# A CIN tower: a step runs layers 1 and 2 of one block, and block 0's tiles are placed by TensorE

## The diff under test

A step now has layer 1 and then layer 2 of the same block; there are 8 steps, all with 16 items of the same kinds. Layer 0 of the next block stands between the two layers. Since layer 2 of a block is now made in its own step, the `xrep` buffer of block n is free when items of step n - 2 are made. Items of kind P go from 70 to 64, of kind F from 26 to 32, of kind D they stay 32. A gather takes four samples of all 32 fields, so that a partition holds 128 elements that lie side by side in `x_rows`. Block 0's `x4` and `z0` no longer go through `x_rows`: its rows are cut in two fp32r parts, spread by a mask over the columns, and TensorE puts them on their partitions with selection matrices. The weights of the cut items are loaded in two parts.

```diff
-STEPS = BLOCKS + 1
+STEPS = BLOCKS
 TOK = ROWS * EMBED
-GROUPS = P // ROWS
-GATHERS = FIELDS // GROUPS
+GROUPS = P // FIELDS
+GATHERS = ROWS // GROUPS
+WIDE = GATHERS * EMBED
...
-LATE_STEPS = 3
-KIND_FIRST = "FFPDPFPD" + "PDPFPDPF"
-KIND_MIDDLE = "PDPFPDPF" + "PDPFPDPF"
-KIND_LATE = "PDPPFPDP" + "PDPPPDPF"
-KIND_LAST = "PDPFPDPF" + "PDPPDPPF"
-KIND = [KIND_FIRST] + [KIND_MIDDLE] * (STEPS - 2 - LATE_STEPS) + [KIND_LATE] * LATE_STEPS + [KIND_LAST]
+KIND = ["PFPDPPDF" + "FPDPPDPF"] * STEPS
...
+ACT_SQ = 1
 ACT_LAYER2 = 3
-ACT_SQ = 0
-ACT_X4 = 1
-ACT_LAYER0 = 9
-ACT_LAYER1 = 12
-DVE_SUM01 = 5
-DVE_SUM2 = 6
-DVE_SQ = 1
-DVE_Z0 = 3
+ACT_X4 = 4
+ACT_LAYER1 = 7
+ACT_LAYER0 = 10
+DVE_SQ = 2
+DVE_SUM2 = 5
+DVE_Z0 = 7
+DVE_SUM01 = 12
 SQ_AFTER = 2
-PE_LAYER0 = 5
-GATHER_AHEAD = 3
-GATHER_AT = (1, 3, 5, 7, 9, 11, 13, 15)
+PE_LAYER0 = 7
+GATHER_NEAR = (1, 3, 6, 7)
+GATHER_FAR = (8, 10, 13, 15)
 WARM = 6
-PE_TOP1 = 10
+PE_TOP1 = 14
...
-        h0 = psum[:, 3, :]
-        h1 = [psum[:, 4, :], psum[:, 5, :]]
+        h0, h1 = psum[:, 3, :], psum[:, 4, :]
+        x4_psum = psum[:, 5, :]
         z_psum = psum[:, 6:8, :]
-        top1_acc = [psum[:, bank, 0:CORE_ROWS] for bank in (0, 1, 3, 4)]
-        top2_acc = [psum[:, bank, 0:CORE_ROWS] for bank in (5, 6)]
+        z0_placed = [psum[:, bank, :] for bank in (6, 7, 1, 2)]
+        select = z_hi[:, 0, :, :].rearrange("p m t -> p (m t)")[:, 0:KT0 * P].rearrange("p (s m) -> p s m", m=P)
+        spread_hi, spread_lo = z_hi[:, 1, 0, :], z_hi[:, 1, 1, :]
+        emb_hi, emb_lo = z_hi[:, 2, 0, 0:WIDE], z_hi[:, 2, 0, WIDE:2 * WIDE]
...
+        def after(it, lag):
+            return L1_END if it <= L1_END < it + lag else it + lag
+        def lows_after(b, it, lag, kind):
+            due = [(s, j) for s in (b - 1, b) for j in ALL if of_kind(s, j, kind)
+                   and min(s * N_ITEMS + after(j, lag), STEPS * N_ITEMS - 1) == b * N_ITEMS + it]
+            return due
...
             def store_x(n):
                 sp.wait_ge(gathered[n], 16 * GATHERS)
-                for first, fields in ((0, FIELDS), (FIELDS, SHIFTS)):
-                    cs = fields // GROUPS
-                    lane = bass.AP(tensor=x_rows.tensor, offset=x_rows[n, first:first + 1, :].offset,
-                                   ap=[[EMBED, P], [GROUPS * TOK, cs], [1, EMBED]])
-                    sp.dma_start(lane, emb[:, n, 0:cs * EMBED].rearrange("p (c e) -> p c e", c=cs)
-                                 ).then_inc(x_stored[n], 16)
+                sp.dma_start(x_rows[n, 0:FIELDS, :].rearrange("f (r t) -> (f r) t", r=GROUPS), emb[:, n, :]
+                             ).then_inc(x_stored[n], 16)
+                if n:
+                    sp.dma_start(x_rows[n, FIELDS:ROWS_KEPT, :].rearrange("f (r t) -> (f r) t", r=GROUPS),
+                                 emb[0:SHIFTS * GROUPS, n, :]).then_inc(x_stored[n], 16)
             def load_x4(n):
                 sp.wait_ge(x_stored[n], 32)
-                wait(sp, x4_ready, n)
+                if n == 1:
+                    sp.wait_ge(zsq_ready, 1)
+                    sp.wait_ge(z0_ready, KT0 - 1)
+                else:
+                    sp.wait_ge(x4_ready, n)
                 sp.dma_start(x4[:, :], x_rows[n, 0:FIELDS, :].unsqueeze(1).broadcast_to([FIELDS, PER, TOK])
                              ).then_inc(x4_loaded, 16)
             def load_z0(n):
-                wait(sp, l0_done, n)
+                sp.wait_ge(l0_done, n)
...
             def load_rep(n, g):
                 if n >= 2:
-                    sp.wait_ge(z_ready, items_until(n - 1, ITEMS.index((2, 2 * g + 1))))
+                    sp.wait_ge(z_ready, items_until(n - 2, ITEMS.index((2, 2 * g + 1))))
...
-            load_x4(0)
-            for j in range(KT0 - 1):
-                load_z0_tile(0, j)
+            sp.wait_ge(x_stored[0], 16)
             for g in range(KT // 4):
                 load_rep(0, g)
             store_x(1)
@@ -325,17 +321,14 @@
             sp.wait_ge(w_lo_ready, 2)
             sp.wait_ge(w0_summed, 1)
-            for b in range(BLOCKS - 1):
-                if b == 0:
-                    for g in range(KT // 4):
-                        load_rep(1, g)
-                if b + 2 < BLOCKS:
-                    store_x(b + 2)
-                    load_x4(b + 2)
-                    load_z0(b + 2)
-                if b:
-                    for g in range(KT // 4):
-                        load_rep(b + 1, g)
+            for g in range(KT // 4):
+                load_rep(1, g)
+            for n in range(2, BLOCKS):
+                store_x(n)
+                load_x4(n)
+                load_z0(n)
+                for g in range(KT // 4):
+                    load_rep(n, g)
...
-            for n in range(GATHER_AHEAD):
+            for n in range(2):
                 for c in range(GATHERS):
                     gather(n, c)
+            for c in range(len(GATHER_FAR)):
+                gather(2, c)
             for b in range(STEPS):
                 for it in ALL:
-                    for c in range(GATHERS):
-                        if it == GATHER_AT[c] and b + GATHER_AHEAD < BLOCKS:
-                            gather(b + GATHER_AHEAD, c)
+                    if it in GATHER_NEAR and b + 2 < BLOCKS:
+                        gather(b + 2, len(GATHER_FAR) + GATHER_NEAR.index(it))
+                    if it in GATHER_FAR and b + 3 < BLOCKS:
+                        gather(b + 3, GATHER_FAR.index(it))
...
+            def place_fields():
+                tiles = [(x4_psum, 0)] + [(bank, 1 + j) for j, bank in enumerate(z0_placed)]
+                pe.wait_ge(select_ready, 1)
+                pe.wait_ge(spread_ready, 1)
+                for bank, s in tiles[0:2]:
+                    pe.matmul(bank, select[:, s, :], spread_hi, start=True, stop=False)
+                pe.wait_ge(spread_ready, 2)
+                for bank, s in tiles[0:2]:
+                    mm = pe.matmul(bank, select[:, s, :], spread_lo, start=False, stop=True)
+                    mm.then_inc(tile_placed if s else x4_placed, 1)
+                for bank, s in tiles[2:]:
+                    pe.matmul(bank, select[:, s, :], spread_hi, start=True, stop=False)
+                    pe.matmul(bank, select[:, s, :], spread_lo, start=False, stop=True).then_inc(tile_placed, 1)
...
-            pe.wait_ge(x_stored[0], 32)
             for _ in range(WARM):
-                pe.matmul(acc1, w0_sb[:, 0, :], w0_sb[:, 0:4, :].rearrange("p k c -> p (k c)"), start=True, stop=True)
+                pe.matmul(acc0, w0_sb[:, 0, :], w0_sb[:, 0:4, :].rearrange("p k c -> p (k c)"), start=True, stop=True)
+            place_fields()
...
+            def cut_rows():
+                act.wait_ge(gathered[0], 16 * GATHERS)
+                act.activation(emb_hi, emb[:, 0, :], ACT.Copy).then_inc(emb_cut, 1)
+                act.wait_ge(x4_placed, 1)
+                act.activation(x4[:, :], x4_psum, ACT.Copy).then_inc(x4_ready, 1)
             def take_squares(n):
-                act.wait_ge(x4_loaded, 16 * (n + 1))
-                wait(act, l0_done, n)
+                if n:
+                    act.wait_ge(x4_loaded, 16 * n)
+                    act.wait_ge(l0_done, n)
+                else:
+                    act.wait_ge(x4_ready, 1)
                 act.activation(zsq_cut[:, :], x4[:, :], ACT.Square)
-                wait(act, y0_ready, n)
-                act.activation(sq_bank(n), x4[:, :], ACT.Square).then_inc(zsq_ready, 1)
+                act.activation(x4_psum, x4[:, :], ACT.Square).then_inc(zsq_ready, 1)
...
-                if n >= 2:
+                if n:
                     act.wait_ge(z_ready, items_until(n - 1, L2_END))
-                relu(h1[n % 2][0:HALF, :], acc1[0:HALF, :], bias_sb[0:HALF, 3:4])
-                relu(h1[n % 2][HALF:P, :], acc1[0:HALF, :], bias_sb[0:HALF, 3:4]).then_inc(h1_ready, 1)
+                relu(h1[0:HALF, :], acc1[0:HALF, :], bias_sb[0:HALF, 3:4])
+                relu(h1[HALF:P, :], acc1[0:HALF, :], bias_sb[0:HALF, 3:4]).then_inc(h1_ready, 1)
                 relu(y01[HALF:P, n % 2, :], acc1[HALF:P, :], bias_sb[HALF:P, 2:3]).then_inc(y1_ready, 1)
...
-            act.dma_start(w_staged, w_cut, max_dma_last_dim=1024).then_inc(w_loaded, 16)
+            act.dma_start(w_staged[:, w_parts[0], :, :], w_cut[:, w_parts[0], :, :], max_dma_last_dim=1024
+                          ).then_inc(w_loaded[0], 16)
             act.dma_start(w_full[:, :, :, :], w_whole, max_dma_last_dim=1024).then_inc(w_whole_loaded, 16)
+            act.dma_start(w_staged[:, w_parts[1], :, :], w_cut[:, w_parts[1], :, :], max_dma_last_dim=1024
+                          ).then_inc(w_loaded[1], 16)
+            act.wait_ge(bias_loaded, 16)
+            fields = bias_sb[:, SEL_AT:SEL_AT + FIELDS].unsqueeze(2).broadcast_to([P, FIELDS, PER])
+            act.activation(select[:, 0, :].rearrange("p (f i) -> p f i", i=PER), fields, ACT.Copy)
+            for j in range(KT0 - 1):
```

(110 more changed lines are left out.)

60 lines of the change are left out of this document (22 added, 38 removed).

## What the kernel has to compute

```python
# e: [2048, 32 fields, 16], one embedding row for each sample and field
def _cin_forward(x, Ws, bs):
    x0, h, xs = x, x, []
    for i in range(3):
        z = (x0[:, :, None, :] * h[:, None, :, :]).reshape(B, F * G, E)
        y = relu(einsum('oc,bce->boe', Ws[i], z) + bs[i])   # 128 outputs
        if i != 2:
            x_keep, h = y[:, :64], y[:, 64:]
        else:
            x_keep, h = y, y
        xs.append(x_keep)
    return sum(concatenate(xs, axis=1), axis=2)
z = _cin_forward(e)
h = concatenate([z, dense_ctx], axis=1)                     # 256 + 16
h = maximum(h @ W_top1 + b_top1, 0)
h = maximum(h @ W_top2 + b_top2, 0)
y = h @ W_top3
```

## The kernel as it stood

| | |
|---|---|
| time, median of 3 runs | 336.4 us (334.82 to 336.76) |
| the profiled execution | 334.66 us; span of its slowest core 332.9 us (the 8 cores 321.1 to 332.9) |
| PE busy | 258.5 us (78%), 844 instructions |
| PE weight load busy | 163.3 us (49%) |
| VectorE busy | 223.3 us (67%), 200 instructions |
| ScalarE busy | 162.9 us (49%) |
| GpSimd busy | 231.3 us (69%), 139 instructions |
| DMA | 50.30 MB, mean 151 GB/s |

### Profiler output for the unedited kernel

The page is one execution under the profiler, slowest core; times in us unless marked ns, Lnnn a source line. Parts: engine busy times, 40 slices in busy tenths (PEclk is TensorE's granted clock), DMA queues, the critical chain, the costliest instruction groups (busy, mean ns, idle before and its releaser), DMA issues.

```text
span 332.9 us, 2683 instructions; the slowest of 8 cores (321.1 to 332.9 us)
## 1 busy us (share of the span) xinstructions
PE 258.5 (78%) x844; PEld 163.3 (49%) x844; DVE 223.3 (67%) x200; ACT 162.9 (49%) x193; POOL 231.3 (69%) x139
## 2 busy tenths in 40 slices
PE   0057534592999889968997899899979897985987
PEld 0023212351657446734674466557636674654555
DVE  0143303933996799679968997899699887949500
ACT  1230204326366636663666377459745964645303
POOL 5787303473599878977898689857957796965800
PEclk9999675598799999999999999899999999996999
DMA  6959949986319964896599469938980997000000
GB/s 164 284 107 235 269 119 243 226 181 146 62 48 244 228 132 140 207 221 116 155 229 218 90 193 224 229 61 233 217 182 4 228 219 186 3 0 1 0 0 0
DMA packets 27584, 50.30 MB, mean 151 GB/s; under 512 B 15633, under 2 KB 20770, under 8 KB 22578
## 3 DMA queue, kind: packets, MB, share of 16 engines
q1 hardware_dynamic: 21858, 46.00, 59.0%
q10 hardware_dynamic: 3664, 3.61, 3.9%
q0 software_dynamic: 2048, 0.53, 1.8%
HBM read 49.34 MB, written 0.79 MB: 151 GB/s over the span
## 4 chain that ended last, share of the span: by engine, by line
DMA 28%; POOL 21%; PE 18%; DVE 16%; issue 11%; ACT 5%; SPq 1%; DVEq 0%; POOLq 0%; ACTq 0%
DMA xrep<-x_rows 18%; POOL z_lo_P L358 12%; POOL emb L347 8%; DVE z_cut L630 6%; PE psum L411 4%; PE psum L422 4%; PE psum L412 4%; DMA x_rows<-emb 3%; DMA emb<-table,index_sb 3%; DMA z<-x_rows 3%; ACT z_hi L544 3%; DVE z_whole L630 3%; DVE psum L630 2%; DVE z_lo_D L638 2%; PE psum L405 2%
## 5 line engine op out<-in xcount | busy, mean ns | idle before, releaser
L358 POOL TENSOR_TENSOR z_lo_P<-z_cut,z_hi 128x1024 fp32r<-128x1024 f32 x70 | 166.6, 2394 | 67.4 <-ACT z_hi L544 67.0
L411 PE MATMUL psum<-z_hi,w_hi 128*128 128x512 f32 x204 | 95.4, 468 | 43.4 <-ACT z_hi L544 43.3
L544 ACT ACTIVATE z_hi<-z_cut 128x1024 fp32r<-128x1024 f32 x70 | 73.6, 1057 | 83.2 <-DVE z_cut L630 80.4
L630 DVE TENSOR_TENSOR z_cut<-xrep,psum 128x1024 f32<-128x1024 f32 x70 | 84.0, 1213 | 18.7 <-DMA xrep<-x_rows 13.1
L412 PE MATMUL psum<-z_hi,w_lo 128*128 128x512 f32 x204 | 84.6, 415 | 0.0
L411 PEld LDWEIGHTS psum<-z_hi,w_hi 128*128 128x128 f32 x204 | 40.7, 200 | 72.2 <-ACT z_hi L544 47.9
L347 POOL DMA_INDIRECT emb<-table,index_sb x64 | 64.2, 1002 | 13.2 <-issue 10.9
L405 PE MATMUL psum<-z_whole,w_full 128*128 128x512 f32 x104 | 52.0, 626 | 4.4 <-DVE z_whole L630 4.4
L412 PEld LDWEIGHTS psum<-z_hi,w_lo 128*128 128x128 f32 x204 | 41.0, 201 | 11.6 <-issue 4.3
L422 PE MATMUL psum<-z_lo_P,w_hi 128*128 128x512 f32 x140 | 46.8, 417 | 0.0
L638 DVE TENSOR_TENSOR z_lo_D<-psum,z_hi 128x1024 fp32r<-128x1024 f32 x32 | 39.0, 1218 | 6.8 <-ACT z_hi L544 6.8
(11 more groups left out here) (36 smaller groups left out, 113.2 us busy)
## 6 DMA issues: line engine op xcount, KB each, us to landing
xrep<-x_rows SPq DMA_DIRECT2D x64, 512.0 KB, 13.3
z<-x_rows SPq DMA_DIRECT2D x7, 1024.0 KB, 7.6
x<-x_rows SPq DMA_DIRECT2D x8, 256.0 KB, 3.2
xrep<-w_cut ACTq DMA_DIRECT2D x1, 1920.0 KB, 12.4
w_full<-w_whole ACTq DMA_DIRECT2D x1, 1024.0 KB, 15.0
emb<-table,index_sb POOLq DMA_INDIRECT x64, 7.6
z<-x_rows SPq DMA_DIRECT2D x4, 256.0 KB, 6.0
x_rows<-emb SPq DMA_DIRECT2D x8, 64.0 KB, 3.7
```

What stands on the lines that cost most here:

```text
L358: pool.tensor_tensor(z_lo["P"][:, slot(b, it, "P", LOW_RING["P"]), :, :], z_cut[:, slot(b, it, "P", CUT_RING), :, :], z_hi[:, slot(b, it, ...
L411: pe.matmul(acc, w_hi[:, w, m, :], z_hi[:, z, m, :], start=(first and m == 0), stop=False)
L544: act.activation(z_hi[:, slot(b, it, "DP", HIGH_RING), :, :], z, ACT.Copy).then_inc(hi_ready, 1)
L630: dve.tensor_tensor(z, xrep[:, n % 2, 2 * p:2 * p + 2, :], h.unsqueeze(1).broadcast_to([P, 2, TOK]), ALU.mult).then_inc(z_ready, 1)
```

## Timing with the edit

Faster: a run takes 7.0% less time than it did.

The changed kernel takes 313.9 us (median of 4 runs, 311.52 to 317.17) where the kernel before takes 336.6 us in the same session; the ratio is 0.930, with a 95% interval of 0.922 to 0.938. The profiled execution took 314.19 us, its slowest core 312.4 us (the 8 cores 305.6 to 312.4).

What follows compares the result with a forecast made beforehand. Two stretches set the time: the start, held by transfers, and steady steps of 32.0 us per 16 items. 336.4 - 13 (start) - 3 (steady part) = 320.4, about 320 us, range 305 to 333.

Steps and rivals of the forecast that it cites:

- the place of the gain: Start of the kernel, where items hang on transfers: it should give most of the gain, 13 us.
- Its size, 13 us: Start: 5 us from item 8 near 55 us against item 4 at 60.15, plus 8 us from four fewer items left.
- block 1's squares near 42 us: VectorE in the start: with block 0's 1.25 MB of loads gone and long store runs, these squares come near 42 us.
- item 8 near 55 us: Start: eight items go ahead of the second hold, so item 8 comes where item 4 stood at 60.15 us.
- 2.0 us for each product: Items left after the start: 120 instead of 124, each priced at 32.0 / 16 = 2.0 us, giving 8 us.
- A net of 3 us gained in the steady part: Steps after the start: earlier replicated-row transfers and less GpSimd work nearly cancel against a drain, leaving 3 us gained.
- Both effects that were named: Steady part: replicated-row transfers start a step earlier, ending their 13.1 us wait; layer 2's wait costs 12 to 24 us.
- the predicted 1.5 to 3: Layer 2's wait for its own layer 1: VectorE and GpSimd lose 1.5 to 3 us a step, 12 to 24 in all.
- The price of the old period: Steady part of the old kernel: a step of 16 items takes 32.0 us, read between 124.01 and 220.01 us.
- The end was predicted to stay: Layer 2 of the last block and the top layers: no change in time.
- GpSimd's six low parts less: GpSimd in the steady part: six fewer low parts, 6 x 2.394 = 14.4 us, not all on the path.
- The way to slower: Start gives little as block 1's store queues behind 4.2 MB; drain costs 4 us a step, clock drops; 342 us, slower 0.07.

## Review

### Why the prediction was right in its outcome, and where it was not

**The main cause.** The kernel got 22.7 us faster (336.6 to 313.9) because the start got shorter, and mostly because of the order of the items (counted from 0, in the order of VectorE's products). VectorE is held at points where its program needs new rows (the squares and the layer 0 of the next block), and these rows come when the transfers bring them. The new order has both layers of block 0, 16 items, and three items of block 1 ahead of what block 2 must bring, the old one 8 items of block 0 and two of block 1. Items 8 to 16 took 20.5 us before and 11.9 after. By the median of the cores the changed kernel is 22.4 us ahead at item 16, 23.2 at item 32 and 18.7 at the end.

With the new step order, the old gathers and stores and no placement, the kernel took 324.05 us, 12.3 us less than the 336.37 of the kernel before in that session, and items 8 to 16 took 11.9 us. With the new gathers and stores, which make long runs, it took 320.31 us, 3.7 less, and with the placement of block 0's tiles by TensorE 313.64, the last 6.7. Over the cores whose mean granted clock stayed above 0.9 the three are 14.3, 3.0 and 3.9 us, as most cores of the two kernels in between had a lower clock. The first figure has in it what came with the order: other kinds of items, an earlier release of the replicated rows, weights in two parts.

That the order matters was shown once more: with the hold for block 1's squares moved behind four more items, the squares themselves came at nearly the same time and item 8, the first of layer 2, came 4.6 us earlier. Of these 4.6 us 1.2 were left at item 32, as the next hold took the rest back; the kernel took 309.0 us.

**The start was predicted as the place of the gain: right. Its size, 13 us, was the term that missed: 23 us.** The prediction took block 1's squares near 42 us, item 8 near 55 us where item 4 had stood at 60.15, and 2.0 us for each product behind them. By the median of the cores three things were otherwise. Item 8 came at 59.5 us, 0.6 and not 5 us ahead of the old item 4 (4.4 us less than predicted). The old kernel then took 33.7 us to its item 16, not 12 x 2.0 = 24 (9.7 more). The changed kernel took 11.9 us for items 8 to 16, not 16 (4.1 more). That makes 13 - 4.4 + 9.7 + 4.1 = 22.4 us. On the slowest core the old kernel waited 5.23 us for layer 0 of block 1 just ahead of item 8, and 5.71 us for the squares of block 2 after item 9. Both waits stood in the trace of the kernel before; the prediction looked at the waits of the first step only.

**Item 8 near 55 us: missed.** It came at 62.23 us on the slowest core and at 59.5 by the median. The squares of block 1 came at 48.80 us on the slowest core and at 45.9 by the median, not near 42. On the slowest core the store of their rows was issued at 35.24 us and took 6.82 us to land (11.59 before), while the replicated rows of block 0 were still moving, and the load behind it took 5.55 us from 42.07. The load found the queues empty: the DMA engines moved 0 GB/s from 42.10 to 44.20 us.

**A net of 3 us gained in the steady part: wrong sign.** Sixteen items take 31.36 us by the median of the cores and took 30.35 before, so some 4 us are lost in the four steps between items 32 and 96. Both effects that were named exist. With the replicated rows released as late as before, and the transfers in the old order, sixteen items take 36.4 us and the kernel 349.0 us, so the early release with its order is worth 5 us a step, and the new order of items needs it. Without the wait of layer 2 for its own layer 1 the kernel took 302.4 us and sixteen items 29.75 us, so that wait costs 1.6 us a step, at the low end of the predicted 1.5 to 3, though VectorE idles 27.6 us there in all, 3.4 a step. The price of the old period was taken from one core, the slowest (32.0 us a step), which waited longer than most. The start was put 10 us too low and the steady part 7 us too high, so the two errors partly cancel in the total of 320 us. That is luck.

**The end was predicted to stay.** From the last product to the end the median core takes 22.6 us, and 20.9 before. It is 20.9 us in the changed kernel's cores whose TensorE kept the clock at 1.00 there, 22.6 in those with 3.4 us at 0.50, and 23.7 or 25.1 in those with 6.8 us.

**GpSimd's six low parts less** gave the 14 us of busy time that were expected (166.6 to 152.5 us). What they gave in time was not measured by itself.

**The way to slower** was a start that gives little, with block 1's store queueing behind the replicated rows, and a drain (the wait of layer 2 for its own layer 1) of 4 us in each step with the clock falling. The store did take 6.82 us, but the drain cost 1.6 us a step, and TensorE's mean granted clock was 1.00 from 100 to 280 us in the profiled execution, where it was busy 162.23 of 180 us.

### What to carry to other kernels

When a program order holds an engine at points that wait for transfers, count the work that stands ahead of each such point, and look at the same points in the second and third step too: moving work ahead of them pays even where the transfers come no earlier, though the next hold can take most of it back (4.6 us at item 8, 1.2 left at item 32). A period should be read from all cores, not from the slowest one. A new dependence inside a step costs less than the idle time it shows, as the next wait behind it takes part of it back (27.6 us of idle time, 11.3 us when it was taken away).

### What was not expected of the hardware

VectorE's product of 128 x 1024 fp32 with one operand in PSUM took 1.20 to 1.23 us whatever GpSimd did. In the run in which layer 2 took its second operand from the weights, so that both operands lay in SBUF, it took 1.21 us at best and up to 5.0 us, while GpSimd's low parts (which read SBUF) went from 2403 to 2535 ns and its gathers from 1002 to 1276 ns on average. All 19 products of the slowest core that took over 1.5 us began while a low part ran. The longest began during the first of two low parts in a row and ended 1.1 us after the second:

```profile
65.68 4.70 POOL L351 TENSOR_TENSOR z_lo_P<-z_cut,z_hi 128x1024 fp32r<-128x1024 f32 x2
66.48 5.00 DVE L670 TENSOR_TENSOR psum<-xrep,w_full 128x1024 f32<-128x1024 f32 x1
```

The Trainium skill, page "SBUF — State Buffer", section "SBUF: two separate sides", says that a VectorE operation with two SBUF inputs and a GpSimd operation that reads SBUF exclude each other for a whole instruction; the trace agrees with it in these two lines.

TensorE's granted clock had a third value, 0.81, between 0.50 and 1.00. In the run with block 0 through the scratch it came in six of eight cores, in stretches that began between 53 and 60 us, right as the clock rose again from the 0.50 of the start or within 4 us of it, and lasted to about 188 us on four cores and to 219 on two; the four had also had it for some us before. It did not come in the profiled execution of the changed kernel. Why it came is open. Cores with a mean below 0.9 were far more frequent in the two kernels with the new order and block 0 through the scratch (54 of 72) than in the changed kernel (2 of 32) or the one before (10 of 56 in the same session). They always came in pairs, 0 and 1, 2 and 3, 4 and 5, 6 and 7: in 45 executions both cores of a pair had such a mean (48 times) or neither. The Trainium skill, page "TensorE: Matmul & The Clock Gate", section "Seeing it yourself", tells of a peak-current limit of 13/16 of the clock that takes a whole die. The value agrees, the extent does not: cores 6 and 7 of the second die kept a mean of 0.967 and 0.957 while cores 4 and 5 had 0.877 and 0.878, and where a die had such a pair (34 times), its other pair had it only 14 times.
